# Moving the odd gate-weight loads to the casting GpSimd queue, and the attention-output and residual loads to ScalarE's queue

**Profiler page.** How to read it: one execution, slowest core, us unless ns; L and a number is a source line. 1 busy time by engine, 2 the same in 40 slices (tenths; PEclk the granted TensorE clock), 3 DMA queues, 4 the chain that set the end, 5 groups by cost and what they waited for, 6 DMA issues and landing times.

```text
span 2459.9 us, 22537 instructions; the slowest of 8 cores (2432.5 to 2459.9 us)
## 1 busy us (share of the span) xinstructions
PE 1621.9 (66%) x7787; PEld 765.5 (31%) x7928; DVE 874.5 (36%) x1621; ACT 563.3 (23%) x827; POOL 181.9 (7%) x300
## 2 busy tenths in 40 slices
PE   1111535534556999288888888888888888277896
PEld 1110212211223444133443434334434343123342
DVE  5555244444442000213333333333333333624454
ACT  2215355455453222311111111111111111100000
POOL 0002222222220000000000000000000000110000
PEclk9999777767778999699999999999999999578998
DMA  8228999999992111212211222222222200498554
GB/s 188 103 69 111 142 141 154 156 145 162 164 174 53 39 37 39 52 26 43 40 27 23 40 43 44 43 43 43 43 43 43 43 18 9 123 188 178 160 169 147
DMA packets 158224, 215.93 MB, mean 88 GB/s; under 512 B 57632, under 2 KB 98592, under 8 KB 154016
## 3 DMA queue, kind: packets, MB, share of 16 engines
q0 software_dynamic: 119424, 104.88, 31.4%
q1 hardware_dynamic: 38688, 109.62, 13.4%
HBM read 277.37 MB, written 41.94 MB: 130 GB/s over the span
## 4 chain that ended last, share of the span: by engine, by line
PE 45%; DMA 27%; DVE 12%; issue 9%; ACT 6%; SPq 1%; POOL 1%; DVEq 0%; ACTq 0%; POOLq 0%
PE pfA L593 28%; DMA pnbg<-nwT 13%; DMA xT_fc<-xT 5%; DMA wg_f<-wgateT 5%; PE pfA L466 4%; PE pS L466 4%; ACT sq_b L738 2%; DVE sT_b L689 2%; DMA wout_sb<-woutT 2%; PE pT L625 2%; DVE mneg_c L197 1%; DMA outT<-outb 1%; PE pS L741 1%; DVE s L918 1%; PE pS L677 1%
## 5 line engine op out<-in xcount | busy, mean ns | idle before, releaser
L593 PE MATMUL pfA<-xnT,wq_sb 128*128 128x512 bf16 x2993 | 711.5, 390 | 55.3 <-ACT q_dim L609 42.6
L593 PEld LDWEIGHTS pfA<-xnT,wq_sb 128*128 128x128 bf16 x3072 | 299.4, 100 | 407.2 <-issue 88.3
L368 PE MATMUL pfA<-xnT,wg_sb 128*128 128x512 bf16 x502 | 139.4, 443 | 346.0 <-ACT gate_stA L378 284.0
L689 DVE TENSOR_TENSOR sT_b<-pS,decT_all 128x512 bf16<-128x512 f32 x128 | 88.3, 690 | 321.8 <-PE pS L677 321.8
L368 PEld LDWEIGHTS pfA<-xnT,wg_sb 128*128 128x128 bf16 x512 | 55.6, 111 | 429.4 <-issue 388.5
L411 ACT ACTIVATE sgp<-pnbg 128x1024 bf16<-128x1024 bf16 x128 | 135.2, 1056 | 195.1 <-DVE Wacc L426 100.1
L746 DVE SCALAR_TENSOR_TENSOR O_st<-pO,csb,gate_h 128x256 bf16<-128x256 f32 x128 | 61.8, 483 | 308.7 <-ACT sq_b L738 304.0
L910 PE MATMUL pfA<-O_sb,wout_sb 128*128 128x512 bf16 x502 | 129.9, 416 | 53.9 <-DVE s L918 41.6
L420 DVE TENSOR_TENSOR sgp<-sgp,sgn 128x1024 bf16<-128x1024 bf16 x128 | 88.3, 690 | 188.6 <-ACT sgn L416 188.6
L416 ACT ACTIVATE sgn<-pnbg 128x1024 bf16<-128x1024 bf16 x128 | 134.6, 1052 | 68.9 <-DMA pnbg<-nwT 66.9
L432 DVE SCALAR_TENSOR_TENSOR Wacc<-sgp,cpos,Wacc 128x1024 f32<-128x1024 bf16 x96 | 123.3, 1284 | 11.1 <-DVE sgp L420 1.4
(11 more groups left out here) (107 smaller groups left out, 1474.8 us busy)
## 6 DMA issues: line engine op xcount, KB each, us to landing
pnbg<-pwT POOLq DMA_DIRECT2D x128, 256.0 KB, 12.5
pnbg<-nwT POOLq DMA_DIRECT2D x128, 256.0 KB, 12.6
wq_sb<-wqkvT POOLq DMA_DIRECT2D x16, 1536.0 KB, 14.0
xtile<-x SPq DMA_DIRECT2D x16, 1024.0 KB, 6.1
xT_fc<-xT SPq DMA_DIRECT2D x16, 1024.0 KB, 8.2
outT<-outb SPq DMA_DIRECT2D x64, 256.0 KB, 3.4
gate_scr<-gate_stA SPq DMA_DIRECT2D x16, 512.0 KB, 8.9
g_scr<-g_st SPq DMA_DIRECT2D x64, 128.0 KB, 1.8
```

Source lines behind the costliest of these rows:

```text
L368: r = e.matmul(pbank[:], wg_sb[b][:, fc * HD:(fc + 1) * HD], xnT[:, fc * T + tg * 512: fc * T + tg * 512 + 512], start=(fc == 0), stop=(fc ...
L593: r = e.matmul(pfA[par][:], wq_sb[hb][:, fc * 384 + sel * 128: fc * 384 + (sel + 1) * 128], xnT[:, fc * T + tg * 512: fc * T + tg * 512 + ...
L689: tst = sch.op("V", (lambda h, jp: lambda e: e.tensor_tensor(out=sT_b[:, jp * 512:(jp + 1) * 512], in0=pS[jp][:], in1=decT_all[:, h * 512: ...
```

**Starting point.**

| | before |
|---|---|
| median of 3 runs | 2456.14 us (2452.31 to 2466.5) |
| the profiled execution | 2461.79 us, span 2459.9 us on its slowest core |
| spans of the eight cores | 2432.5 to 2459.9 us |
| PE busy | 1621.9 us (66%) |
| DVE busy | 874.5 us (36%) |
| ACT busy | 563.3 us (23%) |
| chain that ended last | PE 45%, DMA 27%, DVE 12%, issue 9%, ACT 6% |
| of it, by transfer | `pnbg<-nwT` 13%, `xT_fc<-xT` 5%, `wg_f<-wgateT` 5%, `wout_sb<-woutT` 2% |
| queue q0, software (GpSimd) | 104.88 MB, 31.4% of 16 engines' span |
| queue q1, hardware (SyncE) | 109.62 MB, 13.4% of 16 engines' span |

**Task.**

```python
xn = layernorm(x)
# attention: 16 heads of 128, blocks of 256 tokens
q, k, v = split(silu(xn @ w_qkv.T))
for each block:
    o  = (q * q_decay) @ kv + ((q @ k.T) * diag_decay) @ v
    kv = block_decay * kv + (k * k_decay).T @ v
o = norm_w * o * rsqrt(mean(o * o) + 1e-6)
s = (sigmoid(xn @ w_gate.T) * o) @ w_out.T
# feed-forward: weight from 4 planes of pweight and nweight (2048 x 2048 x 4 each)
W = sum_n (sigmoid(pweight[..., n]) - sigmoid(nweight[..., n])) * exps[n] * sigmoid(mask[n]) * scale
g = silu(xn @ W.T + bias)
out = x + s * g
```

**Modification.** In stage B the gate weights of an odd head came over SyncE's queue as fp32 into `wg_f32`, and VectorE cast them to bf16. Now every head's weights come over GpSimd's queue, cast by the transfer, and the buffer and the cast are gone. In stage D the load of `O_sb` and the 16 loads of `xT_fc` are issued by ScalarE instead of SyncE, each with the waits it had; `g_fc` and the stores stay with SyncE. The rest of the diff lets an operation of a compute engine count as a DMA in the semaphores.

```diff
--- before.py
+++ after.py
@@ -42,8 +42,8 @@
         self.cnt = {}
         self.sem_names = set(["T", "V", "S"])
 
-    def op(self, eng, fn, waits=(), inc=False, sem=None, hard=()):
-        if eng in ("Q", "G"):
+    def op(self, eng, fn, waits=(), inc=False, sem=None, hard=(), dma=False):
+        if eng in ("Q", "G") or dma:
             amt = 16
             assert sem is not None or not inc
         else:
@@ -61,7 +61,7 @@
             if w is None:
                 continue
             ws.append(tuple(w))
-        self.ops[eng].append((ws, fn, inc, sem))
+        self.ops[eng].append((ws, fn, inc, sem, amt))
         if inc:
             self.sem_names.add(sem)
             self.cnt[sem] = self.cnt.get(sem, 0) + amt
@@ -70,7 +70,7 @@
 
     def replay(self, eng_name, eng_obj, sems):
         maxw = {}
-        for ws, fn, inc, sem in self.ops[eng_name]:
+        for ws, fn, inc, sem, amt in self.ops[eng_name]:
             for pse, val in ws:
                 if maxw.get(pse, 0) >= val:
                     continue
@@ -78,7 +78,6 @@
                 eng_obj.wait_ge(sems[pse], val)
             inst = fn(eng_obj)
             if inc:
-                amt = 16 if eng_name in ("Q", "G") else 1
                 if inst is None:
                     inst = eng_obj.nop()
                 inst.then_inc(sems[sem], amt)
@@ -272,7 +271,6 @@
 
         WffnT = sbB("WffnT", (128, NFC * D), BF16)
         wg_sb = [sbB(f"wg_sb{i}", (128, NFC * HD), BF16) for i in range(2)]
-        wg_f32 = sbB("wg_f32", (128, NFC * HD), F32)
         gate_st = [sbB("gate_stA", (128, T), BF16)]
         g_st = [sbB(f"g_st{i}", (128, 512), BF16) for i in range(2)]
         btmp = sbB("btmp", (128, NH * NBITS), F32)
@@ -334,26 +332,13 @@
         tok_comb = {}
         tok_wchunk = {}
 
-        tok_wgl = {}
-
         def emit_wg_load(h):
             b = h % 2
-            if h % 2 == 0:
-                tok_wg[h] = sch.op("G", (lambda h, b: lambda e: e.dma_start(
-                    out=wg_sb[b][:].rearrange("p (c j) -> p c j", j=HD),
-                    in_=wgateT_ap[h].rearrange("(c p) j -> p c j", p=128)))(h, b),
-                    waits=[tok_gmm.get((h - 2, NTG - 1)),
-                           tok_xn if h < 2 else None], inc=True, sem=f"wg{b}")
-            else:
-                tok_wgl[h] = sch.op("Q", (lambda h: lambda e: e.dma_start(
-                    out=wg_f32[:].rearrange("p (c j) -> p c j", j=HD),
-                    in_=wgateT_ap[h].rearrange("(c p) j -> p c j", p=128)))(h),
-                    waits=[tok_wg.get(h - 2),
-                           tok_xn if h < 2 else None], inc=True, sem="wgf")
-                tok_wg[h] = sch.op("V", (lambda h, b: lambda e: e.tensor_copy(
-                    out=wg_sb[b][:], in_=wg_f32[:]))(h, b),
-                    waits=[tok_wgl[h], tok_gmm.get((h - 2, NTG - 1)),
-                           tok_xn if h < 2 else None], inc=True)
+            tok_wg[h] = sch.op("G", (lambda h, b: lambda e: e.dma_start(
+                out=wg_sb[b][:].rearrange("p (c j) -> p c j", j=HD),
+                in_=wgateT_ap[h].rearrange("(c p) j -> p c j", p=128)))(h, b),
+                waits=[tok_gmm.get((h - 2, NTG - 1)),
+                       tok_xn if h < 2 else None], inc=True, sem=f"wg{b}")
 
         def emit_gate_head(h):
             b = h % 2
@@ -850,10 +835,10 @@
                     "(c p) f -> p c f", p=128)))(fc),
                 waits=[tok_prod[NH - 1], tjoin, tsjoin] if fc == 0 else [],
                 inc=True, sem=f"wou{fc}")
-        tok_oload = sch.op("Q", lambda e: e.dma_start(
+        tok_oload = sch.op("S", lambda e: e.dma_start(
             out=O_sb[:].rearrange("p (c t) -> p c t", t=T),
             in_=o_dram.rearrange("c p t -> p c t")),
-            waits=tok_c_done + [tjoin, tsjoin], inc=True, sem="olo")
+            waits=tok_c_done + [tjoin, tsjoin], inc=True, sem="olo", dma=True)
 
         tsr2 = sch.op("S", lambda e: e.activation(
             out=rtmp[:], in_=sumsq[:], func=AF.Sqrt, scale=1.0 / D,
@@ -894,10 +879,10 @@
                 out=g_fc[fb][:], in_=g_dram[fc]))(fc, fb),
                 waits=[tok_ev3.get((fc - 2, NTG - 1)), tjoin, tsjoin] + tok_ffn_done,
                 inc=True, sem=f"gl{fb}")
-            tok_xl[fc] = sch.op("Q", (lambda fc, fb: lambda e: e.dma_start(
+            tok_xl[fc] = sch.op("S", (lambda fc, fb: lambda e: e.dma_start(
                 out=xT_fc[fb][:], in_=xT_ap[fc * 128:(fc + 1) * 128, :]))(fc, fb),
                 waits=[tok_ev3.get((fc - 2, NTG - 1)), tjoin, tsjoin],
-                inc=True, sem=f"xl{fb}")
+                inc=True, sem=f"xl{fb}", dma=True)
             for tg in range(NTG):
                 gidx = fc * NTG + tg
                 pbank = (pfA + pS)[gidx % 4]
```

**After the run.** Change in run time: -1.4%.

| | before | after |
|---|---|---|
| median | 2461.56 us (10 runs) | 2426.1 us (10 runs, 2420.57 to 2434.42) |
| ratio | | 0.9858, 95% interval 0.9839 to 0.9878 |
| span of the profiled execution | 2459.9 us | 2421.4 us |
| gate heads (first gate matmul to first feed-forward matmul), mean of 8 cores | 531.9 us | 495.3 us |
| stage D (first matmul to the end), mean of 8 cores | 286.1 us | 288.3 us |

The kernel became faster by 1.4%. The prediction named 2434 us and a range of 2408 to 2462 us. The other stages hardly moved: the feed-forward product takes 224.8 and 224.5 us, stage C 1127.5 and 1126.7 us. So the gate heads account for all of it (-36.6 us), and stage D for none (+2.2 us). Some executions of these kernels fall into a slower state, in which the cores of one die show a lower granted clock, and the medians and ratios in this document leave them out.

A forecast was written before the change was run, and what follows sets the result against it. The prediction took the gate heads as bound by transfers and stage D by VectorE's loop. Gains of 5 and 18 us gave 2456 - 5 - 18 = 2433 us; it named 2434 us, range 2408 to 2462 us.

The forecast's parts named there:

- recovered idle time: Gate heads: removing VectorE's wait frees about 6 us of idle DMA per odd head, 42 us over seven.
- the price of the casting load: Gate heads: a casting gate load costs 7 to 9 us of DMA time, the fp32 load some 4 us.
- the 33.8 us wait for `xT_fc`: Stage D: the `xT_fc` load, no longer behind the stores, can go a chunk ahead, so VectorE's 33.8 us wait goes.
- the size of the give-back: Stage D: a later `g_fc` costs 15 x 1 us, leaving about 18 us net gain.
- The chances: Whole kernel: faster by over 0.5% with chance 0.69, within 0.5% 0.2, slower by over 0.5% 0.11.
- the path to a slower kernel: Casting load 12 us instead of 8, stage B loses 20 to 30 us; `g_fc` delayed, stage D gains nothing: 2476 us.

**Why the prediction was right in its time and wrong in its split.**

The main cause of the measured 1.4%: before, VectorE's cast of an odd head's fp32 gate weights stood in its list ahead of the work on the next planes. VectorE waited some 15 us for the load, ScalarE stalled behind it, no plane buffer came free, and the DMA engines, which bound the stage, ran dry. With the load kept as it was and only the cast moved behind that work, the kernel was faster by 1.5% (ratio 0.9848), as with the change's gate-weight half alone (0.9864) and with the whole change (0.9858).

**Gate heads: the mechanism was right, the cost set against it was not.** The prediction expected 42 us of recovered idle time (6 us for each of seven odd heads), less 3 to 5 us a head and 5 us for the first, because the casting load would cost the DMA engines 7 to 9 us and the fp32 load 4. Net 5 us (the middle of its own terms gives 9). Measured: 31.4 us gained with the gate-weight half alone, 29.9 us with only the cast moved (533.8 us to 502.4 and 503.9), 36.6 us between the two profiles of the whole change. The step that failed is the price of the casting load. It was read from bytes written per second (97 GB/s against 151), in windows where plane loads were also in flight. Both of these rates are of casting loads, which write half of what they read; the fp32 load writes all of it, so its rate and theirs can't be compared. In the direct comparison the gate heads take 502.4 us with the casting loads and 503.9 us with the fp32 ones: for the stage the two cost the same, though the DMA engines' busy time is 18 us more with the casting ones. This term alone, 26 to 40 us, should have been about nothing.

The idle time was judged about right. These windows of the kernel before, around one wait, show it (DMA share is the column before the last):

```profile
444.00:452.00 8.00, 8.00 (x39) 3.63 (x37) 0.00 (x0) 0.98 (x1) 0.53 (x1) 1.00 1.08 262
452.00:458.00 6.00, 1.77 (x9) 0.59 (x6) 1.07 (x1) 0.00 (x0) 0.00 (x0) 1.00 0.71 156
458.00:462.00 4.00, 0.00 (x0) 0.00 (x0) 3.04 (x6) 2.29 (x3) 0.53 (x1) 0.58 0.03 5
462.00:466.00 4.00, 0.00 (x0) 0.00 (x0) 3.68 (x4) 3.62 (x5) 2.91 (x5) 0.50 0.74 87
466.00:470.00 4.00, 0.00 (x0) 0.00 (x0) 3.70 (x4) 3.72 (x4) 2.10 (x5) 0.50 1.09 133
```

Against a full share of 1.08, the 14 us from 452 to 466 lack 14 - (6 x 0.71 + 4 x 0.03 + 4 x 0.74) / 1.08 = 7.2 us, or 50 us over seven heads. With only the cast moved 30 us came back. Part of the difference is that the packets themselves took longer once the gaps were filled: share times length of the gate heads, on the mean of the cores, is 482 us with the cast in its old place (0.904 x 533.8) and 489 us with it moved (0.971 x 503.9), for the same bytes. The rest is open; that the other cores, which read the same memory, used part of the gap is a guess that no run here tested, and one gap was taken for seven.

**Stage D: wrong.** The prediction said that the 33.8 us wait for `xT_fc` would go, that a later `g_fc` would cost 15 us, and that 18 us would stay. The wait did go, but on the mean of the eight cores VectorE's wait for `g_fc` rose by 34.3 us (87.0 to 121.3) and that for the stores by 1.5 us, against the 35.1 us saved. With this half of the change alone the kernel took 1.0001 times what it took before (0.9985 to 1.0018). The step that failed is the size of the give-back: the prediction took 1 us for each of 15 loads of `g_fc`, and it was 2.3 us. The direction was foreseen, since the `xT_fc` load of chunk `fc + 2` waits for the same event that lets the `g_fc` load of chunk `fc + 1` out. What was missed is how much that costs: before, `xT_fc` was issued behind `g_fc` in the same queue; now `g_fc` shares the engines from its start with twice as many bytes in a queue beside its own, it lands in 7.2 us instead of 5.1, and it is `g_fc` that VectorE needs first. Holding `xT_fc` until `g_fc` had landed brought `g_fc` down to 4.5 us and the stage from 288.3 to 278.4 us.

The Trainium skill, "DMA: Bandwidth & Descriptors", says in "Issuing engines are not separate DMA queues" that DMAs of the scalar, sync and gpsimd engines run on the same 16 DMA engines and interleave, so that a second issuing engine saves only issue time. These traces agree: another issuing engine gave `xT_fc` an earlier place, but its transfer took from that of `g_fc`, which landed 2.1 us later.

**The chances.** That the predicted time lay only 8 us above the measured 2426.1 us is luck in good part, because two errors of opposite sign met: some 30 us too little in the gate heads, 20 us too much in stage D. (The sum also started from 2456 us, the median of three runs; that of ten is 2461.56 us.) Of the path to a slower kernel the first half (a casting load costing 12 us instead of 8) was never near, since the stage is as long with the casting load as with the fp32 load. Its second half, a `g_fc` delayed by 2 us a chunk and nothing gained in stage D, is what happened.

**What to carry to other kernels.**

When a stage is bound by transfers, look for waits that drain the buffers: a wait of an engine that is itself not the bottleneck costs as much as it leaves the DMA engines empty, and it is often only a matter of where the waiting instruction stands in its list. When a load is prefetched, ask which load will then start beside it and which of the two is needed first; give the head start to that one, or prefetch it as well (here the early start of `xT_fc` alone cost all of the 35 us that it saved, and with both loads early stage D was 38 us shorter). Before a stage is read from two profiles, compare the same rows on all cores: the slowest core of one execution need not be that of the other. Before pricing a transfer by GB/s, ask whether the bytes are those read or those written, and compare two variants by the time of the whole stage.

**What the runs showed of the hardware.**

A cast from fp32 to bf16 within the transfer, in rows of 128 elements on GpSimd's queue, costs the stage as much as the plain fp32 load of the same weights on SyncE's (502.4 against 503.9 us of gate heads, eight loads each of the odd heads), though the first writes half the bytes. The DMA engines' busy time is the larger with the casting one, 507 against 489 us.

A load that starts together with a larger one on another queue lands later: a 512 KB load landed in 7.2 us beside a 1 MB load on another queue, in 5.1 us with that load issued behind it on its own queue, and in 4.5 us with it held back until the first had landed (medians, mean of the cores).

A saturated DMA side reads a share of about 1.08 in these profiles, and up to 1.36 before while `w_out` streams in. A share near 1.0 over a long stretch can therefore hide idle time: 0.92 over 50 us held one gap of 7 us.
